# Linear attention in eight layers: bias rows added to the residuals on GpSimd instead of by matmul

## The edit

GpSimd adds the bias rows, now held on all 128 partitions, to the residuals in a second pass of each, and the residuals have two buffers. The two bias matmuls are gone. The transposes of q_n go to up_ps[1]; the down product finishes one tile after another; ScalarE rounds the next up weights in VectorE's place. The order within the periods of TensorE, ScalarE, VectorE and GpSimd is changed as shown. Left out are constants, names, and the first and last layers' own calls.

```diff
-        res_att = sb("res_att", [P, TT, D])
-        res_ffn = sb("res_ffn", [P, TT, D])
+        res_att = sb("res_att", [P, 2, TT, D])
+        res_ffn = sb("res_ffn", [P, 2, TT, D])
...
-        def dve_split_w1(dve, l):
-            dve.wait_ge(s["fold_f"], l)
-            dve.wait_ge(s["up"], l * SEQS * FC)
-            nc.vector.tensor_copy(w1_hi[:, :], fold_w1[:, :]).then_inc(s["w1_split"], 1)
+        def act_w1_hi(act, l):
+            act.wait_ge(s["fold_f"], l)
+            act.wait_ge(s["up"], l * SEQS * FC)
+            nc.scalar.activation(w1_hi[:, :], fold_w1[:, :], ACT.Identity).then_inc(s["w1_split"], 1)
+
+        def dve_w1_lo(dve, l):
             dve.wait_ge(s["w1_split"], l * 2 + 1)
             nc.vector.tensor_tensor(w1_lo[:, :], fold_w1[:, :], w1_hi[:, :].bitcast(F32),
                                     ALU.subtract).then_inc(s["w1_split"], 1)
...
-        def pool_row_att(pool, l, in_use):
-            if in_use:
-                pool.wait_ge(s["att_done"], l * SEQS)
-            nc.gpsimd.tensor_tensor(row_att[0:2, :, :], row_part[:, 0, :].unsqueeze(1).to_broadcast([2, TT, D]),
-                                    row_sum[:, 0, :].unsqueeze(1).to_broadcast([2, TT, D]), ALU.add).then_inc(s["ratt_ready"], 1)
-            pool.wait_ge(s["ratt_ready"], l + 1)
-
-        def pool_g_ffn(pool, l, in_use):
+        def pool_att_rows(pool, l):
+
+            pool.wait_ge(s["t2m"], l * SEQS)
+            pool.sem_inc(s["pool_waited"], 1)
+            nc.gpsimd.tensor_copy(g_att[:, :], raw_g[:, 0, :]).then_inc(s["gatt_ready"], 1)
+            nc.gpsimd.tensor_tensor(att_row[:, :], row_sum[:, 0, :], raw_g[:, 0, :], ALU.subtract).then_inc(s["gatt_ready"], 1)
+
+        def pool_ffn_rows(pool, l, in_use):
             if in_use:
                 pool.wait_ge(s["t1m"], l * SEQS)
             pool.sem_inc(s["pool_waited"], 1)
             nc.gpsimd.tensor_copy(g_ffn[:, :], raw_g[:, 1, :]).then_inc(s["gffn_ready"], 1)
+            nc.gpsimd.tensor_tensor(ffn_row[:, :], row_sum[:, 1, :], raw_g[:, 1, :], ALU.subtract).then_inc(s["gffn_ready"], 1)
...
         def pe_qn_transpose(pe, u):
             pe.wait_ge(s["qn"], u + 1)
+            if is_unit(u - 2):
+                pe.wait_ge(s["gelu"], (u - 2) * FC + 2)
+            for t in range(TT):
+                last = nc.tensor.transpose(tile(up_ps[1], t), q_nt[:, t, :], ident[:, :])
+            last.then_inc(s["qn_ps"], 1)
+
+        def pe_att(pe, u):
+            pe.wait_ge(s["qn_fm"], u + 1)
+            pe.wait_ge(s["kvo_sb"], u + 1)
             if after_first(u):
                 pe.wait_ge(s["h1_s"], u)
             for t in range(TT):
-                last = nc.tensor.transpose(att_flat[:, t * P:(t + 1) * P], q_nt[:, t, :], ident[:, :])
-            last.then_inc(s["qn_ps"], 1)
-
-        def pe_att_bias(pe, u):
-            pe.wait_ge(s["qn_fm"], u + 1)
-            nc.tensor.matmul(att_flat, ones_r[:, :], row_att[:, :, :].rearrange("p t d -> p (t d)"), start=True, stop=False)
-
-        def pe_down_bias(pe, u):
-            if after_first(u):
-                pe.wait_ge(s["h2_s"], u)
-            nc.tensor.matmul(down_flat, ones_r[:, :], row_ffn[:, :, :].rearrange("p t d -> p (t d)"), start=True, stop=False)
-
-        def pe_att(pe, u):
-            pe.wait_ge(s["kvo_sb"], u + 1)
-            for t in range(TT):
-                last = nc.tensor.matmul(att_ps[:, t, :], q_n[:, t * P:(t + 1) * P], kvo[:, :], start=False, stop=(t == TT - 1))
+                last = nc.tensor.matmul(att_ps[:, t, :], tile(q_n, t), kvo[:, :], start=True, stop=True)
             last.then_inc(s["att_done"], 1)
...
+                if j == 1:
+                    pe.wait_ge(s["qn_fm"], min(u + 2, UNITS) if isinstance(u, int) else u + 2)
...
-        def pe_down(pe, u, chunks):
-            for j in chunks:
-                pe.wait_ge(s["gelu"], u * FC + j + 1)
-                for t in range(TT):
+        def pe_down(pe, u, tiles):
+            pe.wait_ge(s["gelu"], u * FC + FC)
+            if after_first(u):
+                pe.wait_ge(s["h2_s"], u)
+            for t in tiles:
+                for j in range(FC):
                     last = nc.tensor.matmul(down_ps[:, t, :], hid[:, j, t * P:(t + 1) * P], w2_use[:, j, :],
-                                            start=False, stop=(j == FC - 1 and t == TT - 1))
-            if chunks[-1] == FC - 1:
+                                            start=(j == 0), stop=(j == FC - 1))
+            if tiles[-1] == TT - 1:
                 last.then_inc(s["down"], 1)
...
-                pe_up(pe, p - 2, keys, (0, 1))
+                pe_up(pe, p - 2, keys, (0,))
             if att:
                 pe_kz(pe, p, b)
             if ffn:
-                pe_up(pe, p - 2, keys, (2, 3))
-            read = pe_bank_job(pe, l, b, p)
+                pe_up(pe, p - 2, keys, (1, 2, 3))
             if att:
                 if b == 0:
                     pe.wait_ge(s["wv_ready"], l + 1)
                 pe_kv_ksum(pe, p)
-            if ffn:
-                if b == 2:
-                    pe.wait_ge(s["w2_ready"], l * 2 + 2)
-                pe_down_bias(pe, p - 2)
+            read = pe_bank_job(pe, l, b, p)
             if proj:
                 if b == SEQS - 1:
                     pe.wait_ge(s["qk_ready"], l + 2)
@@ -841,11 +811,15 @@
             if between:
                 between()
             if ffn:
-                pe_down(pe, p - 2, (0, 1, 2))
+                if b == 2:
+                    pe.wait_ge(s["w2_ready"], l + 1)
+                pe_down(pe, p - 2, (0, 1))
             if att:
                 if b == 0:
                     pe.wait_ge(s["wo_ready"], l + 1)
                 pe_kvo(pe, p)
+            if ffn:
+                pe_down(pe, p - 2, (2,))
             if ln1:
                 if read:
                     pe.wait_ge(*read)
@@ -855,15 +829,11 @@
             if ffn:
                 pe_down(pe, p - 2, (3,))
             if att:
-                if b == 0:
-                    pe.wait_ge(s["ratt_ready"], l + 1)
-                pe_att_bias(pe, p)
+                pe_att(pe, p)
             if state:
                 if ln1:
                     pe.wait_ge(s["z1lo_s"], p)
                 pe_state_transpose(pe, p + 2, (b + 2) % SEQS)
-            if att:
-                pe_att(pe, p)
...
-            nc.scalar.activation(q_n[:, :], att_flat, ACT.Identity).then_inc(s["qn_fm"], 1)
+            nc.scalar.activation(q_n[:, :], up_ps[1][:, :], ACT.Identity).then_inc(s["qn_fm"], 1)
...
                 act_gelu(act, p - 2, range(FC))
+                if b == 1 and in_layers(l, 1, L - 1):
+                    act_w1_hi(act, l)
                 nc.scalar.preload_act_table_set("natural_log_exp_and_others")
...
+            if is_unit(p - 1):
+                nc.scalar.preload_act_table_set("gelu_and_others")
             if ln2 and not (isinstance(p, int) and is_final(p - 3)):
                 act_norm2(act, p, (b - 3) % SEQS)
-            if is_unit(p - 1):
-                nc.scalar.preload_act_table_set("gelu_and_others")
...
         def pool_res_att(pool, u, b):
             z_ready(pool, u)
-            if after_first(u):
-                pool.wait_ge(s["mv1_s"], TT * u)
-            nc.gpsimd.tensor_tensor(res_att[:, :, :], z_tm[:, b, :, :], g_att[:, :].unsqueeze(1).to_broadcast([P, TT, D]),
-                                    ALU.mult).then_inc(s["t2m"], 1)
+            if after_first(u) and after_first(u - 1):
+                pool.wait_ge(s["h1_s"], u - 1)
+            nc.gpsimd.tensor_tensor(res_att[:, b % 2, :, :], z_tm[:, b, :, :], g_att[:, :].unsqueeze(1).to_broadcast([P, TT, D]),
+                                    ALU.mult).then_inc(s["t2a"], 1)
+            pool.wait_ge(s["t2a"], u + 1)
+            nc.gpsimd.tensor_tensor(res_att[:, b % 2, :, :], res_att[:, b % 2, :, :], att_row[:, :].unsqueeze(1).to_broadcast([P, TT, D]),
+                                    ALU.add).then_inc(s["t2m"], 1)
 
         def pool_res_ffn(pool, u, b):
-            if after_first(u):
-                pool.wait_ge(s["h2_s"], u)
+            if after_first(u) and after_first(u - 1):
+                pool.wait_ge(s["h2_s"], u - 1)
             pool.wait_ge(s["z1n"], TT * (u + 1))
-            nc.gpsimd.tensor_tensor(res_ffn[:, :, :], z1_tm[:, :, :], g_ffn[:, :].unsqueeze(1).to_broadcast([P, TT, D]),
-                                    ALU.mult).then_inc(s["t1m"], 1)
+            nc.gpsimd.tensor_tensor(res_ffn[:, b % 2, :, :], z1_tm[:, :, :], g_ffn[:, :].unsqueeze(1).to_broadcast([P, TT, D]),
+                                    ALU.mult).then_inc(s["t1a"], 1)
+            pool.wait_ge(s["t1a"], u + 1)
+            nc.gpsimd.tensor_tensor(res_ffn[:, b % 2, :, :], res_ffn[:, b % 2, :, :], ffn_row[:, :].unsqueeze(1).to_broadcast([P, TT, D]),
+                                    ALU.add).then_inc(s["t1m"], 1)
 
         def pool_period(pool, l, b):
             p = l * SEQS + b
```

(153 more changed lines are left out.)

## The computation

```python
def layer(h, p):
    q = phi(h @ wq + bq); k = phi(h @ wk + bk); v = h @ wv + bv     # phi = elu + 1
    kv = einsum('bshd,bhdm->...', k, v)                             # 16 heads of 16
    z = 1 / (einsum(q, k.sum over s) + 1e-6)
    att = einsum(q, kv, z)
    h = ln(h + att @ wo + bo, g1, be1)
    y = gelu(h @ w1 + c1) @ w2 + c2                                 # 128 -> 512 -> 128
    return ln(h + y, g2, be2)
```

## Baseline

| | |
|---|---|
| median of 3 runs | 912.7 us (911.46 to 913.35) |
| the profiled execution | 911.02 us |
| its span | 909.3 us |
| PE busy | 864.4 us (95%) |
| DVE busy | 766.8 us (84%) |
| ACT busy | 709.8 us (78%) |
| POOL busy | 237.0 us (26%) |
| chain that ended last | PE 81%, DVE 12%, issue 4%, ACT 3% |

### Its profile

The page is one execution under the profiler, slowest core; times in us unless marked ns, Lnnn a source line. Parts: engine busy times, 40 slices in busy tenths (PEclk is TensorE's granted clock), DMA queues, the critical chain, the costliest instruction groups (busy, mean ns, idle before and its releaser), DMA issues.

```text
span 909.3 us, 20518 instructions
## 1 busy us (share of the span) xinstructions
PE 864.4 (95%) x6298; PEld 790.3 (87%) x6298; DVE 766.8 (84%) x2705; ACT 709.8 (78%) x1264; POOL 237.0 (26%) x265
## 2 busy tenths in 40 slices
PE   6699999999999999999999999999999999988876
PEld 4689899999999999999999998999999998877664
DVE  7779888988788878888788888888888788898998
ACT  4489888878888888888888888888888888755543
POOL 5113132222233123222232223222323133111103
PEclk9799999999999999999999999999999999999995
DMA  3300100010000100010000100010000000000002
GB/s 132 73 1 2 41 2 22 1 42 1 0 21 0 41 1 21 0 40 0 1 21 0 41 1 18 3 37 3 1 21 0 0 1 1 11 15 1 1 1 94
DMA packets 21892, 16.26 MB, mean 18 GB/s; under 512 B 3920, under 2 KB 17855, under 8 KB 21824
## 3 DMA queue, kind: packets, MB, share of 16 engines
q1 hardware_dynamic: 20960, 14.95, 5.8%
q10 hardware_dynamic: 864, 0.59, 0.2%
HBM read 13.43 MB, written 2.10 MB: 17 GB/s over the span
## 4 chain that ended last, share of the span: by engine, by line
PE 81%; DVE 12%; issue 4%; ACT 3%; DMA 0%; DVEq 0%; ACTq 0%
PE down_ps L768 22%; PE att_ps L736 6%; PE k_ps L685 6%; PE small_ps L700 6%; PE q_ps L692 6%; PE up_ps L762 4%; PE up_ps L760 4%; PE up_ps L761 4%; PE t_ps L743 3%; PE t_ps L675 3%; PE att_ps L721 2%; PE att_ps L726 2%; DVE st L988 2%; PE small_ps L708 2%; PE down_ps L731 1%
## 5 line engine op out<-in xcount | busy, mean ns | idle before, releaser
L768 PE MATMUL down_ps<-w_use,hid 128*128 128x128 f32 x2048 | 251.6, 276 | 0.0
L768 PEld LDWEIGHTS down_ps<-w_use,hid 128*128 128x128 f32 x2048 | 241.3, 193 | 0.2
L1029 POOL TENSOR_TENSOR res_ffn<-z_tm,g_ffn 128x512 f32<-128x512 f32 x64 | 82.9, 1296 | 435.3 <-DVE h L983 432.0
L1022 POOL TENSOR_TENSOR res_att<-z_tm,g_att 128x512 f32<-128x512 f32 x64 | 81.7, 1276 | 195.1 <-DVE mv L994 195.1
L875 ACT ACTIVATE hid<-up_ps 128x512 f32<-128x512 f32 x192 | 109.2, 598 | 14.4 <-PE up_ps L762 7.7
L1016 DVE TENSOR_TENSOR z_lo<-t_ps,z_hi 128x512 fp32r<-128x512 f32 x64 | 44.3, 692 | 86.7 <-ACT z_hi L924 86.7
L988 DVE BATCH_NORM_STATS2 st<-h 128x6 f32<-128x128 f32 x512 | 110.4, 277 | 0.1
L924 ACT ACTIVATE z_hi<-t_ps 128x512 fp32r<-128x512 f32 x64 | 38.2, 596 | 79.1 <-PE t_ps L743 79.1
L930 ACT ACTIVATE z_tm<-h,shift,rstd 128x128 f32<-128x128 f32 x224 | 91.8, 488 | 0.0
L963 ACT ACT_TABLE_LOAD x63 | 80.8, 1283 | 1.1
L760 PE MATMUL up_ps<-z_hi,w_hi 128*128 128x512 f32 x192 | 80.9, 421 | 0.0
(11 more groups left out here) (201 smaller groups left out, 1869.4 us busy)
## 6 DMA issues: line engine op xcount, KB each, us to landing
raw_w<-in_L_attn_W SPq DMA_DIRECT2D x15, 256.0 KB, 5.0
out_y<-gate_tm SPq DMA_DIRECT2D x8, 256.0 KB, 2.1
bias_bc<-in_L_attn_c SPq DMA_DIRECT2D x7, 256.0 KB, 4.6
x_tm<-in_L_attn_x SPq DMA_DIRECT2D x3, 512.0 KB, 5.0
raw_g<-in_L_attn_g SPq DMA_DIRECT2D x14, 64.0 KB
x_tm<-in_L_attn_x SPq DMA_DIRECT2D x2, 256.0 KB, 3.3
raw_att<-in_L_attn_Wq SPq DMA_DIRECT2D x7, 64.0 KB, 1.8
raw_att<-in_L_attn_Wk SPq DMA_DIRECT2D x7, 64.0 KB, 1.9
```

The lines of the kernel that those rows point to most:

```text
L768: last = nc.tensor.matmul(down_ps[:, t, :], hid[:, j, t * P:(t + 1) * P], w2_use[:, j, :], start=False, stop=(j == FC - 1 and t == TT - 1))
L1022: nc.gpsimd.tensor_tensor(res_att[:, :, :], z_tm[:, b, :, :], g_att[:, :].unsqueeze(1).to_broadcast([P, TT, D]), ALU.mult).then_inc(s["t2m ...
L1029: nc.gpsimd.tensor_tensor(res_ffn[:, :, :], z1_tm[:, :, :], g_ffn[:, :].unsqueeze(1).to_broadcast([P, TT, D]), ALU.mult).then_inc(s["t1m"], 1)
```

## Expected

The prediction took TensorE to bound the kernel between about 60 and 823 us. From 912.7 us it took off 33 us for the two bias passes and added 3 us for lost slack: about 882 us, range 873 to 893.

## Timing with the edit

The edit saved 2.5% of the run time.

The changed kernel takes 888.87 us (median of 4 runs, 887.76 to 889.41) against 912.08 us before: a ratio of 0.9747, 95% interval 0.9724 to 0.9769, so 23.2 us less. The profiled execution took 889.41 us, with a span of 887.7 us.

A forecast was written before the change was run, and what follows sets the result against it.

The forecast's parts named there:

- What bounds the kernel: Between about 60 and 823 us TensorE is busy some 99% of the time, at a granted clock of 1.00.
- The size per period: Two bias passes leaving TensorE's chain save 0.47 to 0.59 us a period, 29 to 36 us in all.
- waits for q_nt: In TensorE's periods nearly all slack ahead of q_nt is used; charged 0.05 us a period, 3 us.
- the passes simply leave the chain: TensorE's bias passes, 0.24 us (down product) and 0.35 us (attention output), go: 0.59 us a period, 36 us over 61.
- no contention: VectorE's passes beside a GpSimd pass keep their usual 0.65 to 0.69 us.
- Rounding w1 on ScalarE: Adds 0.6 us a layer on ScalarE ahead of the reciprocal deviations and costs nothing.
- The beginning and the end: The kernel's two ends are not bound by TensorE and gain nothing.
- The other side: GpSimd's passes or residual waits lengthen VectorE's chain 1.2 us a period: 43 us lost against 33, 923 us; slower 0.07.

## Review

### Why the prediction held, and what in it was off

The forecast was 882 us (873 to 893) from 912.7 us; the change came to 888.87 us, against 912.08 us for the kernel before in the same comparison.

**What bounds the kernel.** The forecast took TensorE as the bound between 60 and 823 us. That held. The main cause of the measured gain is that TensorE no longer does two bias matmuls in each period: with both put back as passes over zeros and all else kept, the changed kernel took 911.69 us, 22.8 us more, which is the kernel before again (ratio 0.9989, 0.9977 to 1.0002). In the middle 50 of the 64 periods of the changed kernel each is 0.44 us shorter, 21.8 us together.

**The size per period.** The forecast said 0.47 to 0.59 us, since the 0.35 us bias pass ahead of the attention product seemed to hold 0.11 us of waiting for q_n, and then took the middle of it. The lower end was right. The attention product that now stands behind q_n takes 1.00 us instead of 0.89, which is that 0.11 us, and a plain period went from 12.48 to 11.99 us. Taking the middle, 33 us instead of 29, was 4 us too much: the term that was mis-sized. Over whole layers it was 0.45 us a period. Against it the forecast charged 3 us for waits for q_nt, VectorE's normalised queries that TensorE transposes. They did not come: in a plain period q_nt was done 0.67 us ahead of its transposes (405.44 against 406.11 us), and in the middle no wait of TensorE was for it. The two errors nearly cancel, which is luck.

**What the gain hangs on.** The forecast had the passes simply leave the chain, and looked for the limit in q_nt. It missed that one pass covered another wait. With the two matmuls left out of the kernel before and nothing else changed, it took 898.73 us, only 14 us less: TensorE came to the state transposes, which write t_ps, at 411.96 us, while VectorE read t_ps for z_lo until 411.99 us, and the 0.44 us of transposes took 0.76 us. With the attention product ahead of the transposes and the kvo copy ahead of z_lo as well it took 880.94 us, 30 us less. And the changed kernel with only the transposes put ahead of the attention product again took 897.16 us. So about half of the gain of the two matmuls needs the new place of the attention product, which the change has. The number of the forecast came out near because the change brings both; the reason it gave covers only one.

**GpSimd.** The forecast said that VectorE's passes beside GpSimd's keep their 0.65 to 0.69 us and expected no contention. This step failed. It looked at q_ks, with an operand in PSUM, and at a reduction, and passed over the row a few us earlier where two instructions of zf_tm, a scaling in SBUF, took 1.20 us behind the start of a GpSimd product; without one they take 0.59 us. k_e, an elementwise pass over a tile in SBUF, went from 0.42 us to a mean of 1.30 us in the middle, because the second residual buffer lets GpSimd's product start ahead of it. With the product held back until k_e was done, k_e took 0.42 us, and the 50 middle periods 620.9 us against 621.0: the 0.88 us filled time in which VectorE had waited for z_hi (61.2 us in 44 periods before, 1.4 us each). So the contention cost next to nothing in the middle, for another reason than the one given. What the long k_e may cost once a layer, through w_lo behind it, that run doesn't show, as w_lo itself met a GpSimd pass there and took 0.98 us instead of 0.68.

**Rounding w1 on ScalarE.** The forecast called it free. For ScalarE that held: the rounded weights w_hi are there long before VectorE takes them up. But the change also put the remaining part, w_lo, last in VectorE's round. VectorE runs without a break from q_nt at 442.14 us, through the long k_e, to w_lo, which ends at 446.64 us, and TensorE waits 0.7 us for it: 4.7 us in seven layers, where the kernel before waited 3.7 us in all for kvo, which stood behind both parts of the split. So the change moved a wait rather than removed it. No run has w_lo at another place. Without the bias matmuls and with just the two moves, neither wait appears in the middle of the kernel, and those 50 periods took 616.9 us against 621.0.

**The beginning and the end.** The forecast gave them no gain and no loss. The end behind the last unit grew from 46.7 to 49.5 us. There VectorE is the path, and four instructions of z_tm took 3.11 us instead of 1.14 beside GpSimd's product and addition; without the additions they took 2.03 us and the end was 47.4 us. The start came 1.6 us later, with a scatter between profiles that is larger, so nothing is shown of it. The kernel without the additions took 883.33 us in all, 5.5 us less than with them; as its middle is no shorter, that is the size of what start, end and their neighbouring periods lose by them at most.

Together, in the two profiles: 26.1 us won between unit 1 and unit 63, less 2.8 us at the end and 1.6 us at the start, is the 21.6 us between their spans, up to rounding. The medians differ by 23.2 us, as the profiled executions differ from them by up to 1 us. The forecast had 30 us for the middle and nothing for the two ends.

**The other side.** The forecast's way to a slower kernel, VectorE's chain longer by 1.2 us a period, got 0.88 us of that. It did little harm, as the slack it met was in front of z_lo and not in front of q_nt.

### What to carry to other kernels

Before you take an instruction off the engine that bounds, look at what the next one waits for, and when that comes: a pass can stand over a wait at no cost, and removing it is then worth only what a reordering behind it makes free. In this kernel the matmuls alone gave 14 us, and with one product moved ahead of the transposes and one copy ahead of a subtraction 30 us. When a second buffer lets GpSimd start earlier, look in the VectorE timeline for passes over SBUF alone that its start now meets, and look first whether the timeline you already have shows such a meeting; the middle of the kernel had room for it, the end had none.

### What the runs showed of the hardware

A VectorE pass that reads and writes SBUF alone and takes 418 ns by itself took 1301 ns when a GpSimd pass had begun ahead of it, and in the period shown ended 0.28 us after it; in turn GpSimd's product, begun while VectorE ran q_nt with two SBUF inputs, took 1655 ns instead of 1272. z_lo, which has one operand in PSUM and one in SBUF, kept its length when it ran beside GpSimd's addition (692 ns before, without a GpSimd pass beside it, and 689 after). For k_e it looks like one waiting for the other, not like both running slower. The Trainium skill, page "SBUF — State Buffer", section "Who interferes with whom", states this: in a mode that uses both ports, or with two SBUF inputs while GpSimd reads SBUF, the one that issues first has the shared ports for the whole instruction and "the other **fully blocks** (not throttle)". By that rule k_e, a tensor_scalar in float32, and z_tm with its inputs last_t and fin_bc should be hit and z_lo spared, and the rows agree: 418 to 1301 ns, 1.14 to 3.11 us, and no change for z_lo.
